# A causal attention and ternary MLP block on eight cores: unit order, masks of the maxima, and end chains

## The chip, the cores and the metric
The kernel runs on the 8 cores of one Trainium2 chip, every core on its own rows of the sequence, with no communication between cores. The metric is the device time in microseconds of the slowest core. Within a core, TensorE (PE) does matmuls into PSUM, VectorE (DVE) the reductions and most elementwise work, ScalarE (ACT) exponents and other functions, GpSimd (POOL) further elementwise work, and SyncE (SP) issues the DMAs.

## The reference
The input x has 2048 rows of 128. The block computes x + LN(attention(LN(x))) and then x + LN(ffn(LN(x))). Cut to what matters here:

```python
q = x @ Wq.T + bq; k = x @ Wk.T + bk; v = x @ Wv.T + bv      # 16 heads of 8, then rope on q and k
scores = jnp.einsum('bhqd,bhkd->bhqk', q, k) * scale + causal
attn = jax.nn.softmax(scores, axis=-1)
out = jnp.einsum('bhqk,bhkd->bhqd', attn, v).reshape(b, t, c) @ Wo.T + bo
x = x + layernorm(out)
h = silu(x_n @ w1.T * s1) * (x_n @ w2.T * s2)                 # x_n = layernorm(x); hidden width 512
h = gelu(h @ h1.T * s); h = gelu(h @ h2.T * s); y = h @ w3.T * s3
x = x + layernorm(y)
```

## The kernel before
Core c owns the rows c, c+8, c+16, ..., so 256 queries, in two halves of 128: j=0 (the first 1024 positions of the sequence) and j=1 (the last 1024). A half-sequence query needs keys only up to its own position, so a j=0 query sees at most 1024 keys and a j=1 query up to 2048. The 16 heads form four groups g of four heads.

A *unit* is one (g, j), so there are eight; the list `ORDER` gives their order. Each unit has two stages. In the first, row maxima: PE multiplies queries by 512 keys at a time into one PSUM bank of a ring of three (`MRING`), and DVE reduces the bank to one maximum per row (`max` entries). The contraction uses half of the rows of the array: p=0 rows 0 to 63, p=1 rows 64 to 127, each into its own bank. `pieces(u)` lists them: for a block t of 64 heads-by-queries rows and a chunk c of keys, c up to t; where c equals t the chunk is on the diagonal and a mask matmul (`masked`, bf16, 512 columns) is put into the bank first. A j=0 unit has 6 entries (4 of them masked), a j=1 unit 14 (4 masked). After the last, DVE reduces the partial maxima to one value per row, PE turns it (`neg`), and DVE writes the negated maximum into the queries, so that scores come out of PE already shifted. In the second stage, *slots* of 256 keys: `st` (scores, four short matmuls, L657), ACT's exponent (L892), on the diagonal two POOL selects (`cut`, L1004), and `pv` (the weighted sum of the values, eight column-tiled f32 products, 16 matmuls in the trace, L681). A short unit (j=0) has 4 slots and a long one (j=1) 8. Scores use two pairs of banks, `SRING`; five exponent tiles, `PRING`.

When a unit's weighted sum is complete, ACT copies it out (`o_copy`, L883). PE turns it (`norm`, L618), and DVE divides by the row sums (L1170, L1172). When all four units of a half j are normalized, its end chain can run: `aturn` (PE turns AT, DVE adds the value bias), `proj` (bias and projection by Wo on PE, statistics on DVE), a root on POOL (`y_root`, L1010), `ln1` (DVE adds the attention to x, statistics again), a second root, `ln2` (DVE forms the normalized rows and x1, the residual without its mean), and `turn` (PE turns the rows, DVE writes XT2 in a high and a low part). Every `neg`, `norm`, `aturn`, `proj` and `turn` takes a bank of the same ring of three as the maxima. The feed-forward network (L757, L765, L792) starts when both halves' XT2 stand and the ring is done.

The order on each engine is written by a planner in Python, `schedule()`, when the kernel is built: it keeps a clock for each engine, lists what can start (the next maximum, the next `st`, the next `pv`, the first of the waiting `turns`), and takes the one with the smallest start time plus a weight from `W`. Where PE would have a gap it adds placeholder matmuls (`fill`, L582, into a scores bank). DVE executes ring entries in ring order, and `ln1`, `ln2` where the planner put them; POOL has cuts, the splitting of the weights in `half`s, and roots, all in one queue in order. `DELAY` puts a unit's `neg` behind the first two maxima of the next unit. A `held` condition keeps ring entries out between `proj` of j=0, whose statistics read the bank itself, and its `ln1`.

Of the kernel before, what the change touches and what calls it, by code (L numbers as in the profile page):

```python
# [11 lines left out]
OWN = ROWS // P  # L12
# [32 lines left out]
MRING = 3  # L45
# [10 lines left out]
KEYS_PACKED = PACK["one_rows"].stop  # L56


ORDER = [(0, 0), (1, 0), (0, 1), (1, 1), (2, 1), (3, 1), (2, 0), (3, 0)]
KEYS_LOAD = [CH, T // OWN, T, T]  # L60
FIRST_UNITS = 1

# [1 line left out]
def key_slots(j):  # L64

    return HBLOCKS * (j + 1) // KPS
# [13 lines left out]

FILL_GAP = 0.15
DELAY = 2
SLOTS = [(u, g, j, kp) for u, (g, j) in enumerate(ORDER) for kp in range(key_slots(j))]
LAST_SLOT = [max(s for s, e in enumerate(SLOTS) if e[0] == u) for u in range(len(ORDER))]
CUTS = [s for s, (u, g, j, kp) in enumerate(SLOTS) if on_diagonal(j, kp)]
# [14 lines left out]
def norm_before(j):  # L100

    return max(u for u, o in enumerate(ORDER) if o[1] == j)

# [1 line left out]
VECTOR_ONLY = ("ln1", "ln2")  # L105


W = (0.44, 0, 1.347, 9.872, 0.088, 1.757, 6.326, 0, 3, 0.309, 0.111)


def schedule():
# [13 lines left out]
    turns = []  # L125
# [25 lines left out]
    def follow(e, end):  # L151
# [7 lines left out]
        elif kind == "ln2":  # L159
            turns.append((end + hop, ("turn", x)))  # L160

    while mx_at < len(FIRST):
        e = maxima[mx_at]
        pe.append(e)
        dve.append(e)
        if e[0] == "neg":
            neg_row[e[1]] = 0.0
            t["dve"] = neg_row[e[1]]
        ring += 1
        mx_at += 1  # L170
    free = [t["dve"]] * MRING
    later = []
    while pv < len(SLOTS) or turns or later:
# [3 lines left out]
            dve.append(e)  # L177
            follow(e, t["dve"])
        found = []
        held = ("proj", 0) in dve and ("ln1", 0) not in dve  # L180
        if turns and not held:
            found.append((max(turns[0][0], free[ring % MRING]), "turn"))
        if mx_at < len(maxima):
            e = maxima[mx_at]
            if e[0] == "max":
                found.append((free[ring % MRING], "max"))
            else:
                found.append((max(free[ring % MRING], max_end[e[1]] + hop), "max"))
# [22 lines left out]
        def urgency(f):  # L211

            beside = f[1] == "max" and maxima[mx_at][0] == "max" and last_max is not None
            start = max(f[0], last_max if beside else t["pe"])
            waits = {"turn": W[0], "max": W[1] if t["dve"] < start + W[2] else W[3],
                     "st": W[4] if t["act"] < start + W[5] else W[6], "pv": W[7] if st - pv >= W[8] else W[9]}
            return start + waits[f[1]] + W[10] * (form(f[1]) != mode)

# [10 lines left out]
        if kind == "max" and maxima[mx_at][0] == "max":  # L229
            e = maxima[mx_at]  # L230
            mx_at += 1
            start = max(ready, t["pe"] if last_max is None else last_max)
            if e[2] == e[3]:
                start += column * CH
            t["pe"] = max(start + column * CH, t["pe"] + 0.01)
            last_max = start if last_max is None else None
            t["dve"] = max(t["dve"], t["pe"] + hop) + bank
            free[ring % MRING] = t["dve"] + hop
            ring += 1
            pe.append(e)  # L240
            dve.append(e)
            max_end[e[1]] = t["dve"] + 0.2
            continue
# [52 lines left out]
for _e in DVE_ORDER:  # L296
    if _e[0] not in VECTOR_ONLY:
        RING_INDEX[_e] = _at
        _at += 1
RING_TILES = _at  # L300
LN_COUNT = {e: n + 1 for n, e in enumerate(e for e in DVE_ORDER if e[0] in ("proj", "ln1"))}
assert all(e[0] in VECTOR_ONLY for e in DVE_ORDER[DVE_ORDER.index(("proj", 0)) + 1:DVE_ORDER.index(("ln1", 0))])


def block_kernel(nc, x_in, own_in, pack_in, wo_in, cos_in, sin_in, maskb_in, bo_in, s3_in,
# [5 lines left out]
    with ctx:  # L311
# [203 lines left out]
        def _(pe):  # L515
# [68 lines left out]
            def masked(n, p):  # L584

                rows = slice(HALF * p, HALF * (p + 1))
                nc.tensor.matmul(ring_tile(n), maskb[rows, 0:P], maskb[rows, P:], start=True, stop=False)  # L587

            def ring_entry(e):
                n = RING_INDEX[e]  # L590
                if n >= MRING:
                    pe.wait_ge(ring_used, n - MRING + 1)
                kind, u, tile = e[0], e[1], ring_tile(n)
                if kind == "max":

                    _, _, t, c, p = e
                    g = ORDER[u][0]
                    if g == 0:
                        pe.wait_ge(kp_copied, c + 1)
                    else:  # L600
                        pe.wait_ge(kp_loaded[g][c * CH // KEYS_LOAD[g]], 16 * 6)
                    pe.wait_ge(q_set, PAIR * (ORDER[u][1] + 1))
                    rows = slice(HALF * p, HALF * (p + 1))
                    queries = QB[rows, g, t * MB:(t + 1) * MB, :, :].rearrange("p b h i -> p (b h i)")
                    if c == t:
                        pe.wait_ge(mask_loaded, 16)
                        masked(n, p)
                    last = nc.tensor.matmul(tile, queries, KP[rows, g, c * CH:(c + 1) * CH], start=(c < t), stop=True)  # L608
                elif kind == "neg":

                    pe.wait_ge(m_ready, u + 1)
                    for t in range(HMT):
                        last = nc.tensor.matmul(tile[:, t * P:(t + 1) * P], mx[:, t, :], identr[:, :],  # L613
                                                start=True, stop=True)
                elif kind == "norm":

                    pe.wait_ge(o_copied, u + 1)
                    last = nc.tensor.transpose(tile[:, 0:P], OT[:, u, :], ident)  # L618
                elif kind == "aturn":

                    pe.wait_ge(ring_used, RING_INDEX["norm", norm_before(u)] + 1)
                    last = nc.tensor.transpose(tile[:, 0:P], AT[:, u, :], ident)
                elif kind == "proj":
                    if u:
                        bias(u)
                    pe.wait_ge(ring_used, RING_INDEX["aturn", u] + 1)
                    last = nc.tensor.matmul(tile[:, 0:C], aT[:, u, :], wo[:, :], start=False, stop=True)
                else:
                    pe.wait_ge(x2n_ready, 2 - e[1])
                    last = nc.tensor.transpose(tile[:, 0:P], yn[:, e[1], :], ident)  # L630
                last.then_inc(ring_ready, 1)
# [397 lines left out]
        def _(dve):  # L1029
# [82 lines left out]
            def projected(j):  # L1112
                return yb[:, :] if j else ring_tile(RING_INDEX["proj", j])[:, 0:C]

            def entry(e):
                kind = e[0]
                if kind in VECTOR_ONLY:
                    j = e[1]
                    if kind == "ln1":

                        n = LN_COUNT["proj", j]
                        dve.wait_ge(y_rstd, n)
                        dve.wait_ge(own_loaded, 16)
                        nc.vector.scalar_tensor_tensor(out=Xown[:, j, :], in0=projected(j), scalar=rstd[:, n - 1:n],
                                                       in1=Xown[:, j, :], op0=ALU.mult, op1=ALU.add
                                                       ).then_inc(sum_ready if j else ring_used, 1)
                        nc.vector.tensor_tensor(shift[:, j:j + 1], mv[:, j, 0:1], rstd[:, n - 1:n],
                                                ALU.mult).then_inc(shift_ready, 1)
                        if j:
                            dve.wait_ge(sum_ready, 1)  # L1130
                        else:
                            dve.wait_ge(ring_used, RING_INDEX["proj", 0] + 1)
                        dve.wait_ge(shift_ready, OWN - j)
                        norm_stats(Xown[:, j, :], j, LN_COUNT[e])
                    else:
                        n = LN_COUNT["ln1", j]
                        dve.wait_ge(y_rstd, n)
                        nc.vector.tensor_scalar(yn[:, j, :], Xown[:, j, :], mv[:, j, 0:1], rstd[:, n - 1:n],
                                                ALU.subtract, ALU.mult).then_inc(x2n_ready, 1)
                        dve.wait_ge(shift_ready, OWN - j)  # L1140
                        nc.vector.tensor_scalar(x1[:, j, :], Xown[:, j, :], shift[:, j:j + 1], None,
                                                ALU.subtract).then_inc(x1_ready, 1)
                    return
                n = RING_INDEX[e]
                tile = ring_tile(n)
# [19 lines left out]
                elif kind == "norm":  # L1165
# [2 lines left out]
                    g, j = ORDER[u]  # L1168
                    heads = tile[:, 0:P].rearrange("p (h v) -> p h v", h=HG)
                    nc.vector.reciprocal(rec[:, u, :, :], heads[:, :, D:VW]).then_inc(rec_ready, 1)  # L1170
                    dve.wait_ge(rec_ready, u + 1)
                    nc.vector.tensor_tensor(  # L1172
                        AT[:, j, g * QUAD:(g + 1) * QUAD].rearrange("p (h d) -> p h d", h=HG), heads[:, :, 0:D],
                        rec[:, u, :, :].broadcast_to([P, HG, D]), ALU.mult).then_inc(ring_used, 1)
# [51 lines left out]
            firsts(4)  # L1226
            for e in DVE_ORDER[len(FIRST):]:
                entry(e)

            def hA_rest(m):  # L1230
                dve.wait_ge(hA_high, m + 1)
# [110 lines left out]
```

## Time and profile before

| | us |
|---|---|
| median of 3 runs (130.12 to 130.16) | 130.15 |
| the profiled execution, slowest core | 129.84 |
| its span on the profiled core (core 5; all cores 126.5 to 128.1) | 128.1 |
| PE busy in the span | 120.0 |
| DVE | 89.8 |
| ACT | 68.1 |
| POOL | 64.2 |

The span runs from the first to the last instruction of a core. A busy time is the time in which an engine worked on some instruction; ends of matmuls are modelled, and placeholders count as busy. The granted clock of TensorE was full (0.996 of 2.4 GHz, the mean of the profiled core). An idle stretch costs only where the engine is the one that the others wait for.

### The profile page before, as it was taken

The numbers are of one execution on the slowest core, as the hardware profiler recorded it, in microseconds if no ns is written. First come the engines' busy times: TensorE is split into PE (matmuls) and PEld (weight loads), VectorE is DVE, ScalarE is ACT, GpSimd is POOL, SyncE is SP. The second block draws the span as 40 slices with busy tenths as digits, with TensorE's granted clock in tenths as the row PEclk, the third lists the DMA queues.
The fourth block names the chain that finished last, engine by engine and source line by source line (L and its number), as shares of the span: only waits on it lengthen the run. The fifth ranks groups of instructions, "written<-read, shape, count | busy, mean of one in ns | idle before, by whom it ended". The sixth has DMA issues, their size and how long they took to land.

```text
span 128.1 us, 3665 instructions; the slowest of 8 cores (126.5 to 128.1 us)
## 1 busy us (share of the span) xinstructions
PE 120.0 (94%) x1416; PEld 84.8 (66%) x1416; DVE 89.8 (70%) x225; ACT 68.1 (53%) x122; POOL 64.2 (50%) x116
## 2 busy tenths in 40 slices
PE   5999987999899999999999999999999998999970
PEld 2444476367666855577777767887776545999960
DVE  0364699689889999989988989897424575813142
ACT  1444176963873610695685486687776100849130
POOL 8567615503318699985974986913443150000011
PEclk9999999999999999999999999999999999999998
DMA  2899996354447888432220000000000000000001
GB/s 72 149 260 162 259 220 204 58 77 104 124 131 123 159 174 143 113 121 91 87 82 0 5 0 5 0 8 0 5 0 5 0 0 5 0 0 0 0 5 41
DMA packets 5490, 9.59 MB, mean 75 GB/s; under 512 B 865, under 2 KB 2402, under 8 KB 5282
## 3 DMA queue, kind: packets, MB, share of 16 engines
q1 hardware_dynamic: 5474, 9.36, 31.6%
q8 instruction: 12, 0.20, 0.6%
q14 instruction: 4, 0.03, 0.1%
HBM read 6.86 MB, written 0.13 MB: 55 GB/s over the span
## 4 chain that ended last, share of the span: by engine, by line
PE 70%; DMA 7%; DVE 7%; ACT 5%; issue 4%; SPq 2%; POOLq 1%; POOL 0%; DVEq 0%; ACTq 0%
PE PS L681 14%; PE PS L608 12%; PE PS L657 9%; PE PS L765 9%; DMA X<-in_x 7%; PE PS L582 7%; ACT PR L892 5%; PE PS L587 4%; PE PS L534 3%; PE PS L757 3%; PE PS L613 2%; PE PS L575 2%; DVE K L1094 1%; DVE K L1085 1%; DVE K L1102 1%
## 5 line engine op out<-in xcount | busy, mean ns | idle before, releaser
L1151 DVE TENSOR_REDUCE mpart<-PS 128x1 f32<-128x512 f32 x80 | 50.1, 684 | 3.4 <-PE PS L608 3.0
L892 ACT ACTIVATE PR<-PS 128x1024 f32<-128x1024 f32 (+3 forms) x48 | 36.5, 812 | 19.3 <-PE PS L657 19.2
L608 PE MATMUL PS<-KP,QB 64*128 64x512 f32 x80 | 32.3, 523 | 0.1
L1004 POOL TENSOR_SCALAR_AFFINE_SELECT PR<-PR 128x64 f32<-128x64 f32 x64 | 14.6, 258 | 19.0 <-ACT PR L892 19.0
L657 PE MATMUL PS<-QB,KP 64*128 64x256 f32 (+3 forms) x192 | 22.1, 281 | 0.6 <-ACT PR L892 0.2
L582 PE MATMUL PS<-warm 128*128 128x512 bf16 x76 | 20.3, 402 | 1.4 <-POOL warm L928 1.4
L657 PEld LDWEIGHTS PS<-QB,KP 64*128 64x128 f32 x192 | 18.7, 185 | 4.1 <-ACT PR L892 2.8
L681 PE MATMUL PS<-PR,values 128*32 128x128 f32 (+7 forms) x768 | 21.3, 246 | 0.0
L681 PEld LDWEIGHTS PS<-PR,values 128*32 128x32 f32 x768 | 15.9, 109 | 5.1 <-issue 3.2
L1010 POOL TENSOR_TENSOR rstd<-var,nhalf 128x1 f32<-128x1 f32 x6 | 3.5, 587 | 24.6 <-DVE var L1110 24.6
L608 PEld LDWEIGHTS PS<-KP,QB 64*128 64x128 f32 x80 | 12.4, 189 | 4.6 <-issue 1.6
L582 PEld LDWEIGHTS PS<-warm 128*128 128x128 bf16 x76 | 7.6, 103 | 9.9 <-issue 2.7
L995 POOL TENSOR_SCALAR h_high<-h 128x512 fp32r<-128x512 f32 x8 | 11.9, 1493 | 0.0
L943 POOL TENSOR_TENSOR Klow<-K,Khigh 128x512 fp32r<-128x512 f32 x4 | 5.1, 1271 | 11.9 <-ACT Khigh L815 11.9
L991 POOL TENSOR_TENSOR h_low<-h,h_high 128x512 fp32r<-128x512 f32 x8 | 10.2, 1281 | 0.6
L587 PE MATMUL PS<-maskb 64*128 64x512 bf16 x32 | 10.4, 386 | 0.1
L1034 DVE BATCH_NORM_STATS2 stats<-X 128x6 f32<-128x128 f32 x16 | 3.5, 278 | 6.7 <-DMA X<-in_x 6.7
L534 PE MATMUL PS<-XT,pack 128*128 128x512 f32 x16 | 7.8, 611 | 0.1
L827 ACT ACTIVATE XN<-X,nmr,rstd 128x128 f32<-128x128 f32 x12 | 5.1, 484 | 4.6 <-DVE nmr L1048 4.6
L906 ACT ACTIVATE silu<-PS,pack 128x256 f32<-128x256 f32 x4 | 1.9, 475 | 9.2 <-PE PS L757 9.2
L948 POOL MEMSET KP<- 128x2048 f32 x3 | 5.4, 1803 | 1.4 <-DVE XN L1051 1.4
L938 POOL TENSOR_TENSOR rstd<-var,nhalf 128x4 f32<-128x4 f32 x4 | 4.0, 1012 | 3.1 <-DVE var L1041 2.9
(119 smaller groups left out, 175.2 us busy)
## 6 DMA issues: line engine op xcount, KB each, us to landing
h<-in_h SPq DMA_DIRECT2D x8, 256.0 KB, 2.7
X<-in_x SPq DMA_DIRECT2D x4, 256.0 KB, 8.1
cos<-in_cos SPq DMA_DIRECT2D x4, 256.0 KB, 8.9
sin<-in_sin SPq DMA_DIRECT2D x4, 256.0 KB, 8.1
KP<-Khigh SPq DMA_DIRECT2D x8, 128.0 KB, 3.8
w<-in_w SPq DMA_DIRECT2D x1, 512.0 KB, 7.4
KP<-Khigh SPq DMA_DIRECT2D x8, 64.0 KB, 2.3
KP<-Klow SPq DMA_DIRECT2D x4, 128.0 KB, 4.2
```

The costliest lines, as they stand in the source:

```text
L534: last = nc.tensor.matmul(PS[:, bank_of(k) + a, :], const("wk")[:, a * C:(a + 1) * C], XT[:, cols_of(k)], start=True, stop=True)
L582: nc.tensor.matmul(PS[:, bank, :], warm[:, 0:P], warm[:, :], start=True, stop=True)
L587: nc.tensor.matmul(ring_tile(n), maskb[rows, 0:P], maskb[rows, P:], start=True, stop=False)
L608: last = nc.tensor.matmul(tile, queries, KP[rows, g, c * CH:(c + 1) * CH], start=(c < t), stop=True)
L657: last = nc.tensor.matmul(PS[:, SBANK + PAIRS_G * (s % SRING) + p, at:at + blocks * PAIR_COLS], KP[rows, g, kt * P:(kt + 1) * P], QB[rows, ...
L681: last = nc.tensor.matmul(PS[SLOT * h:SLOT * (h + 1), OB, q0:P], values[:, first:first + SLOT], weights, start=(kt == 0), stop=(kt == HBLO ...
L765: return nc.tensor.matmul(PS[:, bank + m, 0:ROWS], weights[w][:, k, m * P:(m + 1) * P], inputs[x][:, k, :], start=(k == 0 and n == 0), sto ...
L892: nc.scalar.activation(PR[:, s % PRING, :, :, :].rearrange("p m (k b) c -> p (m k) (b c)", k=KPS)[:, :, 0:width], PS[:, bank:bank + PAIRS_ ...
L991: nc.gpsimd.tensor_tensor(parts[1][:, k, :], whole_w[:, k, :], parts[0][:, k, :], ALU.subtract).then_inc(w_split, 1)
L995: nc.gpsimd.tensor_scalar(parts[0][:, k, :], whole_w[:, k, :], 1.0, None, ALU.mult).then_inc(w_high, 1)
L1004: nc.gpsimd.affine_select(out=edge, in_=edge, pattern=[[0, PAIRS_G], [0, PAIR], [CORES, STEP]], base=CORES - 1, channel_multiplier=-1, com ...
L1151: nc.vector.tensor_reduce(dst, tile, AX.X, ALU.max).then_inc(ring_used, 1)
```

## The change
The order of the units becomes one short, four long, three short. From the sixth unit on (`SIDE_BY_SIDE_FROM = 5`), the masks for both row halves of a diagonal chunk are issued one after the other ahead of both products, after a wait for the second bank. The planner gets other weights, one of them new (`W[11]`), and a `level` for waiting end-chain steps: steps of j=0 and final turns first, other steps of j=1 next, norms of j=0 last, unless the last norm waits. Nothing of the ring comes between `proj` of j=0 and its `ln2`. The x1 of j=0 moves behind all planned entries of DVE, and the count that a norm waits for follows the new order.

```diff
-ORDER = [(0, 0), (1, 0), (0, 1), (1, 1), (2, 1), (3, 1), (2, 0), (3, 0)]
+ORDER = [(0, 0), (0, 1), (1, 1), (2, 1), (3, 1), (1, 0), (2, 0), (3, 0)]
...
+SIDE_BY_SIDE_FROM = 5
...
-W = (0.44, 0, 1.347, 9.872, 0.088, 1.757, 6.326, 0, 3, 0.309, 0.111)
+W = (0.405, 0, 4.317, 12.364, 0.087, 4.996, 10.85, 0, 3, 0.161, 0.109, 0.088)
...
+    def level(e):
+        if e[0] == "norm":
+            last = any(f[1] == ("norm", norm_before(0)) for f in turns)
+            return 1 if ORDER[e[1]][1] == 1 else 0 if last else 2
+        return 0 if e[1] == 0 or e[0] == "turn" else 1
...
-        held = ("proj", 0) in dve and ("ln1", 0) not in dve
+        held = ("proj", 0) in dve and ("ln2", 0) not in dve
         if turns and not held:
+            turns.sort(key=lambda f: (level(f[1]), f[0]))
             found.append((max(turns[0][0], free[ring % MRING]), "turn"))
         if mx_at < len(maxima):
             e = maxima[mx_at]
-            if e[0] == "max":
+            if e[0] == "max" and e[2] == e[3] and e[4] == 0 and e[1] >= SIDE_BY_SIDE_FROM:
+                found.append((max(free[ring % MRING], free[(ring + 1) % MRING]), "max"))
+            elif e[0] == "max":
                 found.append((free[ring % MRING], "max"))
...
-            waits = {"turn": W[0], "max": W[1] if t["dve"] < start + W[2] else W[3],
+            waits = {"turn": (0.0, W[11], W[0])[level(turns[0][1])] if turns else 0.0, "max": W[1] if t["dve"] < start + W[2] else W[3],
...
-            if e[2] == e[3]:
+            if e[2] == e[3] and (e[1] < SIDE_BY_SIDE_FROM or e[4] == 0):
                 start += column * CH
...
+NORM_COUNT = {e[1]: n + 1 for n, e in enumerate(e for e in DVE_ORDER if e[0] == "norm")}
...
                     if c == t:
                         pe.wait_ge(mask_loaded, 16)
-                        masked(n, p)
+                        if u < SIDE_BY_SIDE_FROM:
+                            masked(n, p)
+                        elif p == 0:
+                            masked(n, 0)
+                            if n + 1 >= MRING:
+                                pe.wait_ge(ring_used, n - MRING + 2)
+                            masked(n + 1, 1)
...
+            def shifted(j):
+                dve.wait_ge(shift_ready, OWN - j)
+                nc.vector.tensor_scalar(x1[:, j, :], Xown[:, j, :], shift[:, j:j + 1], None,
+                                        ALU.subtract).then_inc(x1_ready, 1)
...
-                        dve.wait_ge(shift_ready, OWN - j)
-                        nc.vector.tensor_scalar(x1[:, j, :], Xown[:, j, :], shift[:, j:j + 1], None,
-                                                ALU.subtract).then_inc(x1_ready, 1)
+                        if j:
+                            shifted(j)
...
-                    dve.wait_ge(rec_ready, u + 1)
+                    dve.wait_ge(rec_ready, NORM_COUNT[u])
...
             for e in DVE_ORDER[len(FIRST):]:
                 entry(e)
+
+            shifted(0)
```

## Rows read from the trace of the kernel before

**Rows 1.** Stretches: start:end, length, busy us (instructions) of PE, PEld, DVE, ACT, POOL; clock, DMA.
```profile
50.57:60.34 9.77, 9.53 (x134) 6.78 (x133) 9.18 (x18) 6.60 (x8) 7.94 (x11) 1.00 0.37 112
60.34:70.59 10.25, 10.25 (x198) 7.79 (x197) 9.25 (x17) 6.54 (x9) 7.57 (x14) 1.00 0.18 54
70.59:80.58 9.99, 9.85 (x174) 7.44 (x178) 9.16 (x16) 6.54 (x9) 8.21 (x11) 1.00 0.01 3
80.58:90.09 9.51, 9.51 (x202) 7.77 (x191) 7.52 (x15) 6.64 (x9) 4.81 (x14) 1.00 0.01 3
90.09:98.04 7.95, 7.66 (x200) 5.95 (x201) 2.86 (x15) 5.35 (x11) 3.83 (x17) 1.00 0.02 4
98.04:107.47 9.43, 9.03 (x44) 4.27 (x43) 6.31 (x29) 1.56 (x2) 2.34 (x4) 1.00 0.00 0
```

**Rows 2.** Instructions in time, start us, duration us: the first reductions of the stream.
```profile
36.18 3.68 DVE L1151 TENSOR_REDUCE mpart<-PS 128x1 f32<-128x512 f32 x6
```

**Rows 3.** The chain of waits: start us, us, what; near the end of the attention.
```profile
90.59 1.03 ACT PR L892
```

**Rows 4.** Instructions in time: the neg of the seventh unit.
```profile
85.62 0.42 DVE L1162 SCALAR_TENSOR_TENSOR QB<-PS,QB 128x256 fp32r<-128x256 f32 x1 [0.23 <-PE PS L613]
```

**Rows 5.** The chain of waits around 80 us: masks, their products, products without masks.
```profile
78.78 0.33 PE PS L587 x2
79.11 0.23 PE PS L608
...
80.93 0.43 PE PS L608 x2
```

**Rows 6.** Instructions in time from the last norms to the network, and a late root.
```profile
97.72 0.19 DVE L1172 TENSOR_TENSOR AT<-PS,rec 128x32 f32<-128x32 f32 x1
98.04 0.28 ACT L883 ACTIVATE OT<-PS 128x128 f32<-128x128 f32 x1 [1.20 <-PE PS L681]
98.26 0.35 DVE L1177 TENSOR_SCALAR aT<-PS,pack 128x128 f32<-128x128 f32 x1 [0.35 <-PE PS L622]
99.01 0.19 DVE L1172 TENSOR_TENSOR AT<-PS,rec 128x32 f32<-128x32 f32 x1
...
100.78 0.34 DVE L1177 TENSOR_SCALAR aT<-PS,pack 128x128 f32<-128x128 f32 x1
...
102.41 0.35 DVE L1124 SCALAR_TENSOR_TENSOR Xown<-yb,rstd,Xown 128x128 f32<-128x128 f32 x1
102.55 0.63 POOL L1010 TENSOR_TENSOR rstd<-var,nhalf 128x1 f32<-128x1 f32 x1 [1.02 <-DVE var L1110]
...
103.71 0.55 POOL L1010 TENSOR_TENSOR rstd<-var,nhalf 128x1 f32<-128x1 f32 x1 [0.53 <-DVE var L1110]
...
104.71 0.34 DVE L1138 TENSOR_SCALAR yn<-Xown,mv,rstd 128x128 f32<-128x128 f32 x1
...
105.24 0.14 PEld L630 LDWEIGHTS PS<-pack,yn 128*128 128x128 f32 x1
...
106.75 0.14 PEld L630 LDWEIGHTS PS<-pack,yn 128*128 128x128 f32 x1 [0.44 <-DVE XT_low L1190]
...
107.12 0.29 DVE L1188 CAST XT_high<-PS 128x128 fp32r<-128x128 f32 x1 [0.29 <-PE PS L630]
...
107.47 0.39 PE L757 MATMUL PS<-XT_high,w_high 128*128 128x256 f32 x1 [0.38 <-DVE XT_high L1188]
...
124.99 0.63 POOL L1010 TENSOR_TENSOR rstd<-var,nhalf 128x1 f32<-128x1 f32 x1 [0.34 <-DVE var L1110]
...
125.76 0.35 DVE L1259 SCALAR_TENSOR_TENSOR yn<-yn,rstd,x 128x128 f32<-128x128 f32 x1 [0.28 <-POOL rstd L1010]
```

**Rows 7.** Instructions in time: norms on PE, two together and one alone.
```profile
94.69 0.44 PE L618 MATMUL PS<-pack,OT 128*128 128x128 f32 x2
...
95.61 0.33 PE L618 MATMUL PS<-pack,OT 128*128 128x128 f32 x1
```

**Rows 8.** Instructions in time: the output copy of the last long unit.
```profile
92.20 0.28 ACT L883 ACTIVATE OT<-PS 128x128 f32<-128x128 f32 x1
```

More of the change, by code:

```diff
@@ L300 @@
 RING_TILES = _at
+NORM_COUNT = {e[1]: n + 1 for n, e in enumerate(e for e in DVE_ORDER if e[0] == "norm")}
+assert all(NORM_COUNT[u] < NORM_COUNT[norm_before(j)] or u == norm_before(j) for u, (g, j) in enumerate(ORDER))
 LN_COUNT = {e: n + 1 for n, e in enumerate(e for e in DVE_ORDER if e[0] in ("proj", "ln1"))}
```

## The prediction
> **What bounds the kernel now.** I read the busy time by stretch first, then the chain of waits, then the instructions in order of time around the end. The stretches [rows 1] are cut where the vector engine writes a unit's negated maxima into the queries ("neg"); the last cuts are the copy of the last unit's output (98.04) and the first matmul of the network (107.47). What the reader is to see: in the long units, 50.57 to 80.58, the vector engine is busy 9.2 of some 10 us and PE all of it (the ends of matmuls are modelled, so this is not PE at its peak), so the two are nearly balanced at 9.77, 10.25 and 9.99 us from neg to neg. In 80.58 to 90.09 (two short stages, 4.75 each) the vector engine falls to 7.52 of 9.51, and up to 98.04 it is nearly free (2.86 of 7.95): there PE and ScalarE's exponents finish eight slots. The chain of waits has two pieces in that stretch in which PE stands for one exponent of 1.03 us [rows 3], of which one stands for both. From 98.04 to 107.47 run the two end chains, j=1 and j=0, 9.43 us; the network behind them, 20.6 us, is not touched. So the time is a sum of three parts: the stream to the last weighted sum, the end chains, the network.
>
> **1. The order of the units: the early part.** The second unit becomes a long one. Nothing of it can be scored until its 14 maxima are in, and two of the next unit's stand ahead of the neg (DELAY). These are 16 reductions from 36.18 us on. Six back to back took 3.68 us [rows 2], 0.613 each, so 9.8 us, and with 0.2 for the rest the second neg stands at 46.2. PE has only the first unit's four slots in that time; the vector engine stays full. Then come three intervals of a long unit, for which I take the measured 9.77, 10.25 and 9.99 [rows 1]: the neg of the last long unit is at 76.2. Before, it is at 80.58, with one short unit less behind it. The keys of a group are wanted six reductions (3.7 us) earlier; I cost that at nothing, since in this stretch no engine stood for a transfer; a copy that landed late would cost its own delay, at most those 3.7.
>
> **2. The late part.** From the neg of the last long unit to the last output copy was 98.04 - 80.58 = 17.46 us. Now one short unit more lies in it: 4.75, the mean short stage. Bounds: 3.97 (half of 7.95, short units with no maxima beside them [rows 1]) and 5.04 (the first stage, 80.58 to 85.62 [rows 4]). I take 4.75, since maxima run beside two of the three. 76.2 + 17.46 + 4.75 = 98.4.
>
> **3. Masks for both banks at once.** In the last three units there are six diagonal pairs. In the chain the two masks of a pair took 0.33 us and the two products behind them 0.23; a pair without masks took 0.43 [rows 5]. The two masks are on different row halves; run side by side, at most half of the 0.33 goes, 1.0 us for six. By the difference (0.56 against 0.43) masks cost only 0.13 a pair, half of which is 0.4 for six. Below, there may be a loss: the first mask now waits for two free banks of three, so one reduction of 0.61 is left on the vector engine to cover PE's two steps, and what PE does first (scores, weighted sums) can make it late by some 0.3, 1.8 for six, less the 2.0 us of slack that it has in 80.58 to 90.09. Behind the waiting mask in PE's queue stand scores and sums, and ScalarE waits for those. I take -0.6, between the two readings: the last output copy at 97.8, 0.2 earlier than before. The planner's changed weights (maxima and scores are nearly never held back now) can move it either way: the vector engine's idle time of 60.34 to 80.58 is 1.8 us of 20.2, which bounds the gain, and I take as much for the loss and zero for the sum.
>
> **4. The end chains.** The j=1 units are now the second to fifth, so their chain (norm, turn of AT, projection, two layer norms, turn) can run beside the last two units. Behind the last copy j=0 alone is left. Its steps, from start to start [rows 6]: copy 98.04 to AT 99.01, 0.97; AT 97.72 to aT 98.26, 0.54; aT 100.78 to GpSimd's root 102.55, through projection and statistics, 1.77; the root's 0.63 and back to the vector engine (124.99 + 0.63 to 125.76) 0.14, so 0.77; the sum 102.41 to the second root 103.71, 1.30; its 0.55 and 0.14 back, 0.69; normalized rows 104.71 to the turn 105.24, 0.53; the turn 106.75 to the first matmul of the network 107.47, 0.72. Sum 7.29, and 0.1 for placeholder matmuls that overshoot their gap: 7.4 against 9.43, so -2.0. Moving x1 of j=0 behind the turn is worth nothing: the vector engine stood idle 0.29 us before its cast at 107.12 anyhow [rows 6], and later it waits for the first silu.
>
> **5. What the hidden chain costs where it goes.** On PE it is a turn, a bias, a projection and a turn, about 1.3 us at some 0.3 each; two exponent waits of 1.03 [rows 3] have room for them, so I count nothing; without that cover it is the 1.3. On the vector engine it is about 12 small instructions of 0.15 to 0.35, some 3.6 us; from 90 us on it has 5 us free. It waits twice for GpSimd's root (0.2 + 0.6 + 0.14, near 1 us) with whatever is planned behind it, and GpSimd's cuts, for which weighted sums wait, stand behind the root. I take 0.3, bounds 0 and 2.
>
> The trace has two norms together in 0.44 us and one alone in 0.33 [rows 7], so a step that comes alone costs 0.11 more than half a pair. The Trainium skill explains it and speaks against scattering them ("TensorEngine Tiling (Array Packing)", Key Properties): changing the tiling mode drains the array. With seven such places (four norms, turn, projection, turn) the sum would be 0.8 us higher by that rule, against my 0.
>
> **Sum.** 97.8 + 7.4 + 0.3 = 105.5 against 107.47: -2.0 us. The profiled execution took 129.84 us (span 128.1 and 1.7 around it), so 127.9; the median of the runs is 130.15, 0.3 above the profiled one, so 128.2.
>
> **Rivals.** (a) The hidden chain holds up the stream: slower. Its place is the vector engine's queue ahead of the last neg. The last long unit's output was copied at 92.20 [rows 8], 11.6 us after its neg; now that is 87.8, while the last neg is due at 76.2 + 3 x 4.75 = 90.5. So the chain may begin 2.7 us before the maxima are done. If its 3.6 us and two waits of 1 us go ahead of them, less 2.0 us of slack, the last neg slips 3.6 us: 131.8; a partial slip gives 130.5 to 131. It decides from a slip of 2 us on, where the end chain's gain is gone. For it: the planner weighs a j=1 step nearly as little as a score, and a diagonal pair that waits for two banks lets it by. Against it: maxima have weight 0. (b) The planner puts the j=1 chain behind everything, because maxima, scores and sums always win; then only the 0.2 of part 3 and a few tenths of order come: 129.7. For it: before, all of j=1's chain came at the very end, though its last unit was copied at 92.20 [rows 8]; against it: that step's weight was 0.44 and is now 0.088. (c) Maxima put first take out most of the vector engine's idle time, 1.8 us in two long intervals and 2.0 in the short ones; half of it reaches the end: 126.3. For it: that idle time exists; against it: PE is full there too.
>
> **How the numbers follow.** The forecast has 0.50 (127.2 to 129.2), (a) 0.20, (b) 0.17, (c) 0.13. Within 0.2% of before is 129.9 to 130.4, about what a measurement of this kernel can tell from no change: 0.07, mostly out of (b) and (a)'s small slips. Slower 0.21, faster 0.72. The range goes from 126.4, where the stronger half of (c) is left out, to 130.8, where the dearer half of (a) is.
>
> **What would show it.** The second neg near 46 us, the fifth near 76; the last output copy between 97 and 98.5; from there 7.4 us to the network, with j=1's roots on GpSimd before 97 us. Wrong if the last copy is after 99.8, if the vector engine waits for a root while maxima are due, or if j=1's chain still lies behind the last copy.

## The result and the profile after

The changed kernel takes 129.56 us (median of 6 runs, 129.51 to 129.97) against 130.16 for the kernel before (6 runs beside it): ratio 0.9958, interval 0.9940 to 0.9976. It is faster by 0.4%, 0.6 us, where 2.0 us and a time of 128.2 were forecast. The time lies in the stated range (126.4 to 130.8), but the gain is less than a third of the forecast one.

Stretches of the changed kernel, cut in the same way as [rows 1]: start:end, length, busy us (instructions) of PE, PEld, DVE, ACT, POOL; clock, share of the DMA engines, GB/s.

```profile
35.74:46.39 10.65, 10.23 (x107) 5.66 (x108) 10.26 (x18) 3.39 (x6) 7.90 (x13) 1.00 0.63 130
46.39:56.10 9.71, 9.52 (x134) 6.77 (x133) 9.18 (x17) 6.59 (x8) 7.73 (x11) 1.00 0.85 149
56.10:66.35 10.25, 10.25 (x197) 7.77 (x196) 9.24 (x17) 6.55 (x9) 7.53 (x14) 1.00 0.37 85
66.35:76.49 10.14, 10.14 (x175) 7.80 (x178) 9.43 (x18) 6.54 (x9) 8.15 (x12) 1.00 0.08 22
76.49:82.80 6.31, 6.08 (x130) 4.34 (x122) 5.02 (x14) 4.75 (x6) 4.56 (x6) 1.00 0.02 4
82.80:88.42 5.62, 5.62 (x134) 4.62 (x123) 4.36 (x10) 3.90 (x7) 2.39 (x11) 1.00 0.01 3
88.42:92.83 4.41, 4.11 (x90) 3.15 (x89) 3.35 (x10) 2.79 (x7) 1.94 (x9) 1.00 0.01 4
92.83:99.46 6.63, 6.48 (x158) 4.96 (x159) 3.16 (x15) 3.72 (x7) 3.62 (x15) 1.00 0.01 2
99.46:107.19 7.73, 7.10 (x33) 3.34 (x33) 4.34 (x20) 1.56 (x2) 1.66 (x3) 1.00 0.01 2
```

The second neg stands at 46.39, the long intervals are the old ones to within 0.15 us, and the neg of the last long unit is at 76.49. After it three short stages take 6.31, 5.62 and 4.41 us, where 4.75 each was expected. The last output copy falls at 99.46 instead of 97.8, and from there it is 7.73 us to the network instead of the 9.43 of before [rows 1]. The network itself is unchanged (20.6 us).

The three short stages and the rest up to the last copy have to be read together. In PE's order the changed kernel has the scores of 43 of the 48 slots ahead of the last neg, order_only (below) those of 40, so its short stages are longer and its last stretch is shorter (6.63 us against 7.96). What counts is the sum from the last long neg to the last copy: 22.97 us here, 22.32 in order_only.

Different profiled executions start their stream up to 1.05 us apart. So this table counts from each kernel's own first neg (35.63 before, 35.74 after), and gives in the last column what the runs measured. The names are those of the experiments below.

| kernel | last long neg | last neg | last copy | copy to network | network starts | ratio to before (interval) |
|---|---|---|---|---|---|---|
| before | 44.95 | 54.46 | 62.41 | 9.43 | 71.84 | 1 |
| forecast for after | 40.57 | 54.8 | 62.17 | 7.4 (and 0.3) | 69.87 | 0.985 |
| after | 40.75 | 57.09 | 63.72 | 7.73 | 71.45 | 0.9958 (0.9940 to 0.9976) |
| order_only | 40.47 | 54.83 | 62.79 | 9.43 | 72.22 | 1.0028 (1.0014 to 1.0042) |
| masks_apart | 40.75 | 57.12 | 63.74 | 7.73 | 71.47 | 0.9977 (0.9962 to 0.9991) |
| no_masks | 40.60 | 56.49 | 63.08 | 7.73 | 70.81 | 0.9936 (0.9913 to 0.9958) |
| root_last | 40.78 | 57.11 | 63.73 | 7.73 | 71.46 | 0.9964 (0.9947 to 0.9981) |
| chain_behind | 40.72 | 57.07 | 63.27 | 9.24 | 72.51 | 1.0044 (1.0018 to 1.0070) |
| norms_late | 40.62 | 57.56 | 64.29 | 7.73 | 72.02 | 1.0008 (0.9989 to 1.0027) |
| turn_early | 40.76 | 57.11 | 63.74 | 7.53 | 71.27 | 0.9947 (0.9931 to 0.9963) |
| turn_trim | 40.75 | 57.09 | 63.44 | 7.08 | 70.52 | 0.9924 (0.9900 to 0.9948) |
| trim_more | 40.77 | 57.11 | 63.46 | 7.08 | 70.54 | 0.9905 (0.9884 to 0.9926) |
| behind_scores | 40.76 | 57.09 | 63.73 | 7.53 | 71.26 | 0.9993 (0.9972 to 1.0015) |
| old_stream | 40.45 | 54.79 | 64.14 | 7.06 | 71.20 | 0.9970 (0.9954 to 0.9985) |
| spread_norms | 41.06 | 56.17 | 64.76 | 7.08 | 71.84 | 1.0016 (0.9999 to 1.0033) |

Where the intervals of two variants overlap, as those of the changed kernel and turn_trim just do, only the stages of their profiled executions separate them. Those are one execution each; kernels with the same orders agree in them to 0.03 us.

### The profile page after: what moved, and what is told of

Same layout as the page of the kernel before. It is cut to its first block, busy times and chain, and to the rows that moved or that the text cites. A ratio compares the mean times of both kernels' runs of the same rounds, so it can differ in the third digit from the quotient of the medians.

```text
span 127.8 us, 3658 instructions; the slowest of 8 cores (126.5 to 127.8 us)
## 1 busy us (share of the span) xinstructions
PE 119.6 (94%) x1410; PEld 84.0 (66%) x1415; DVE 89.6 (70%) x225; ACT 68.7 (54%) x122; POOL 64.2 (50%) x116
## 4 chain that ended last, share of the span: by engine, by line
PE 82%; DVE 7%; ACT 4%; issue 3%; POOL 1%; POOLq 1%; DVEq 0%; ACTq 0%
PE PS L594 14%; PE PS L699 14%; PE PS L626 12%; PE PS L675 10%; PE PS L783 9%; PE PS L546 6%; PE PS L599 4%; ACT PR L910 4%; PE PS L775 3%; DVE mpart L1173 2%; PE PS L631 2%; PE PS L587 2%; PE PS L575 2%; PE PS L537 1%; DVE K L1120 1%
## 5 line engine op out<-in xcount | busy, mean ns | idle before, releaser
L626 PE MATMUL PS<-KP,QB 64*128 64x512 f32 x80 | 30.5, 522 | 0.2
L675 PE MATMUL PS<-QB,KP 64*128 64x256 f32 (+3 forms) x192 | 20.4, 281 | 0.6 <-ACT PR L910 0.5
L675 PEld LDWEIGHTS PS<-QB,KP 64*128 64x128 f32 x192 | 17.3, 185 | 4.0 <-ACT PR L910 2.4
L626 PEld LDWEIGHTS PS<-KP,QB 64*128 64x128 f32 x80 | 11.6, 189 | 4.8 <-DVE mpart L1173 1.8
L599 PE MATMUL PS<-maskb 64*128 64x512 bf16 x32 | 9.0, 386 | 0.4 <-DVE mpart L1173 0.3
```

The lines of the kernel that those rows point to most:

```text
L675: last = nc.tensor.matmul(PS[:, SBANK + PAIRS_G * (s % SRING) + p, at:at + blocks * PAIR_COLS], KP[rows, g, kt * P:(kt + 1) * P], QB[rows, ...
```

## Experiments

**order_only.** The kernel before with the new `ORDER`, nothing else.

```diff
-ORDER = [(0, 0), (1, 0), (0, 1), (1, 1), (2, 1), (3, 1), (2, 0), (3, 0)]
+ORDER = [(0, 0), (0, 1), (1, 1), (2, 1), (3, 1), (1, 0), (2, 0), (3, 0)]
```

> The kernel before with the new order of the units and nothing else (old masks, old weights, end chains of both halves behind the last output copy as before). Theory S (the late part is full: a third short unit at the end costs more than the one at the beginning did): the last output copy falls at 99 us or later and the end chains take their old 9.4 us, so the time is 131.0 to 131.8. Theory W (the late part lost its time to single waits that came with the hidden chain and the planner's weights): the last copy is near 98, time within 0.4 of before, 130.0 to 130.5.

Measured: 130.28 us against 129.89, slower by 0.28%. Its stretches from the last long neg on, to be set against those of the changed kernel above:

```profile
76.08:81.14 5.06, 5.06 (x114) 4.17 (x105) 4.36 (x10) 3.94 (x5) 4.57 (x6) 1.00 0.02 3
81.14:86.07 4.93, 4.93 (x93) 3.99 (x93) 4.32 (x8) 2.70 (x5) 1.62 (x8) 1.00 0.02 5
86.07:90.44 4.37, 4.17 (x90) 3.31 (x90) 3.17 (x7) 2.67 (x5) 2.02 (x9) 1.00 0.00 0
90.44:98.40 7.96, 7.62 (x200) 5.90 (x201) 2.86 (x15) 5.35 (x10) 3.64 (x16) 1.00 0.02 4
```

The short stages are 5.06, 4.93 and 4.37, 4.79 on the mean. The last copy is at 98.40, which is what parts 1 and 2 of the prediction gave (98.4; part 3 adds the masks). Theory S falls. All seven norms that can run ahead of the last copy stand behind the last neg here, as in the kernel before. By itself the order costs 0.4 us; what the changed kernel lost beyond that came with something else.

**masks_apart and no_masks.** The orders of the changed kernel kept; in the first each mask stands ahead of its own product again, in the second the masks of the last three units are left out, so that the product starts the bank.

```diff
-                        if u < SIDE_BY_SIDE_FROM:
-                            masked(n, p)
-                        elif p == 0:
-                            masked(n, 0)
-                            ...
-                            masked(n + 1, 1)
+                        masked(n, p)                      # masks_apart
+                        if u < SIDE_BY_SIDE_FROM:         # no_masks
+                            masked(n, p)
```

> The changed kernel with its orders kept as planned, but each mask directly ahead of its own product again. If masks side by side are worth what I took (0.6 us), the time rises from 129.6 to 130.2; if PE has slack at the diagonal chunks or the wait for the second bank eats the gain, it stays at 129.5 to 129.7; if the wait costs more than the masks gain, it falls below 129.4.

> The changed kernel without any mask matmul in the maxima of the last three units (12 of the 32 mask matmuls left out; the maxima then cover a few keys that the causal mask forbids). It bounds what any arrangement of these masks can give. If masks on one row half already ran beside the products on the other, they cost PE 0.12 us a pair at most: the last output copy comes 0.3 to 0.8 us earlier, the time is 128.8 to 129.3. If they cost nothing even so, because exponents and the vector engine set the pace there, it stays at 129.4 to 129.6. If the prediction's reading were right (0.33 us of PE per pair), it would be 2 us less, 127.6.

Measured: masks_apart has the changed kernel's stages to 0.03 us and a time of 129.53 us. The same pair in time, first in the changed kernel, then in masks_apart (start us, duration us, engine, line, operation, out<-in, count):

```profile
86.56 0.39 PE L599 MATMUL PS<-maskb 64*128 64x512 bf16 x2
86.60 0.58 PE L626 MATMUL PS<-KP,QB 64*128 64x512 f32 x2
...
87.02 0.59 PE L675 MATMUL PS<-QB,KP 64*128 64x192 f32 x8
```

```profile
86.46 0.41 PE L599 MATMUL PS<-maskb 64*128 64x512 bf16 x2
86.50 0.60 PE L620 MATMUL PS<-KP,QB 64*128 64x512 f32 x2
86.92 0.59 PE L669 MATMUL PS<-QB,KP 64*128 64x192 f32 x8
```

In both, all four matmuls start within 0.07 us (the second mask at the same time as the first in the changed kernel, some 0.02 us later in masks_apart), the first product 0.04 us behind the first mask, and the next scores 0.46 us behind it. Written alternately, the four matmuls already overlapped. So they did in the kernel before, where a pair with masks is followed by a pair without:

```profile
78.72 0.39 PE L587 MATMUL PS<-maskb 64*128 64x512 bf16 x2
78.76 0.58 PE L608 MATMUL PS<-KP,QB 64*128 64x512 f32 x2
79.18 0.52 PE L657 MATMUL PS<-QB,KP 64*128 64x128 f32 x8
...
80.86 0.50 PE L608 MATMUL PS<-KP,QB 64*128 64x512 f32 x2
81.19 0.40 PE L657 MATMUL PS<-QB,KP 64*128 64x256 f32 x4
```

The next scores start 0.46 us after the first pair and 0.33 us after the second, so the masks cost 0.13. The chain's two pieces of about 0.33 (masks) and 0.23 (products), which [rows 5] has for before, are there in both kernels as well: they are one line's share of a common stretch and not the time of two masks one after the other. Without the masks altogether the last copy comes 0.64 us earlier (63.08), 0.11 for each of six pairs, close to the 0.13 of the start times. So 0.64 us was the whole price of these masks, and arranging them won none of it. Nor did the wait for a second bank cost anything, since masks_apart is without it and has the same stages.

**chain_behind.** The stream's orders kept, the chain of j=1 moved behind the last weighted sum again, on PE, DVE and POOL.

```diff
+move(PE_ORDER, [("aturn", 1)], ("norm", 7))
+move(PE_ORDER, [("proj", 1)], ("aturn", 0))
+move(DVE_ORDER, ...)    # aturn, proj, ln1, ln2 of j=1 likewise
+move(POOL_ORDER, [("rstd", 0)], ("rstd", 1))
```

> The changed kernel with the orders of its stream kept, but aturn, projection, root and both layer norms of j=1 moved behind the last weighted sum again, as in the kernel before. Theory P (the chain's steps cost PE their own time in the stream: aturn 0.13 us, bias and projection 0.87): the last output copy comes 0.6 to 1.0 us earlier than in the changed kernel (about 98.6 instead of 99.5), and the tail grows by some 2 us, so the time is 130.4 to 130.9. Theory W (the stream's own order by the new weights cost the 0.7 us): the last copy stays at 99.3 or later, and the time is 131.2 to 131.6.

Measured: last copy 0.45 us earlier (63.27 against 63.72), between what the two theories allowed (0.6 to 1.0, or 0.2 at most), tail 9.24, time 130.56. The chain costs 0.45 us in the stream and saves 1.51 behind it: 1.06 net. Most of the 0.45 arises between two groups of scores, first in the changed kernel, then in chain_behind:

```profile
94.04 0.71 PE L675 MATMUL PS<-QB,KP 64*128 64x256 f32 x8
...
95.19 0.45 PE L657 MATMUL PS<-bo,ones 1*128 1x128 f32 x2
95.58 0.49 PE L645 MATMUL PS<-wo,aT 128*128 128x128 f32 x2
...
96.11 0.44 PE L675 MATMUL PS<-QB,KP 64*128 64x128 f32 x4
```

```profile
93.52 0.71 PE L689 MATMUL PS<-QB,KP 64*128 64x256 f32 x8
...
95.21 0.44 PE L689 MATMUL PS<-QB,KP 64*128 64x128 f32 x4 [0.28 <-ACT PR L924]
```

It is 2.07 us from scores to scores with bias and projection between them, and 1.69 without, where PE waits for an exponent. The wait hides a part of the two steps, not all.

The other half of the surplus over order_only, 63.27 - 62.79 = 0.48, belongs to what is still different in the stream: the order of maxima, scores and sums, which follows the new weights, the new levels and the planner's condition of two free banks, and four norms of j=1 ahead of the last neg, where order_only has none.

**norms_late.** Norms of the second to fourth unit moved to directly ahead of the fifth unit's.

```diff
+move(PE_ORDER, [("norm", u) for u in (1, 2, 3)], ("norm", 4))
+move(DVE_ORDER, [("norm", u) for u in (1, 2, 3)], ("norm", 4))
```

> The changed kernel with the norms of the second, third and fourth unit moved from between the maxima to directly ahead of the fifth unit's norm. The stage after the fifth neg took 6.31 us in the changed kernel and 5.06 with the order of the units alone; two of these norms lie in it and take banks of the ring. If the norms are what makes it long, it falls to 5.1 to 5.5 us and the last copy comes 0.3 to 0.8 us earlier: 128.8 to 129.3. If it is the order of scores and maxima by the new weights, the stage stays above 5.8, and the time is 129.5 to 129.9, as four norms now stand ahead of the last neg.

Measured: the first short stage is 6.05 us, without its two norms 0.26 less but still 1 us longer than in order_only. It also holds the scores of five slots, where order_only has four in that stage: the new order makes it long. How much of that comes back later, as shorter work behind the last neg, this run does not tell. The stage with the four norms grows from 4.41 to 5.14, and the last copy comes 0.57 later; the time of 130.10 us is above both expectations.

**old_stream and spread_norms.** The stream of order_only, the norms and the chain of j=1 put in by hand. (In the orders below, st and pv are followed by the slot, norm and neg by the unit, all counted from 0.) In old_stream four norms stand together in the wait behind the last neg, the turn ahead of the scores of slot 43, the projection ahead of those of slot 46; in spread_norms three of the four norms stand singly behind earlier negs. Both have the order of turn_trim (below) behind the last copy, except for a few placeholders.

```diff
 old_stream (from the last neg)
+... st40 st41 pv38 pv39 norm1 norm2 norm3 norm4 st42 aturn1 st43 pv40 pv41 st44 st45 pv42 pv43 proj1 norm0 st46 norm5 st47 ...
 spread_norms
+norm1 behind neg3, norm2 behind neg5, norm3 behind neg6, norm4 ahead of st42, the rest alike
```

> The stream as the old weights plan it for the new order of units (as in order_only: last copy 98.40), masks one by one, but the norms and the chain of j=1 put by hand into the waits of PE behind the last neg, and the tail of turn_trim. Theory P: the chain's steps cost PE about 0.7 us there too, last copy at 99.1, tail 7.2, network at 106.3 and the time near turn_trim's, 128.6 to 128.9. Theory W: the waits for exponents cover them, the last copy stays at 98.4 to 98.6, and the time is 128.0 to 128.3.

> old_stream with the norms of the second, third and fourth unit taken out of the group of four ahead of a slot's scores and put singly behind a neg (the fourth, sixth and seventh), and the placeholder as in trim_more. Theory Q: the 0.5 us by which the group of four delayed those scores comes back, the single norms cost 0.1 each: last copy 0.3 to 0.6 us earlier than in old_stream, 128.8 to 129.1. Theory P: 129.3 to 129.5 as before.

Measured: old_stream's last copy is at 64.14, 1.35 us behind order_only's, though up to the last neg the two agree (54.79 and 54.83). Its 129.47 us are more than both theories allowed. The exponent waits did not cover the steps. Where it went, at the norms and the turn (old_stream):

```profile
91.98 0.55 PE L638 MATMUL PS<-pack,OT 128*128 128x128 f32 x3
...
92.81 0.33 PE L638 MATMUL PS<-pack,OT 128*128 128x128 f32 x1 [0.28 <-DVE AT L1192]
...
93.07 0.44 PE L677 MATMUL PS<-QB,KP 64*128 64x128 f32 x4
...
93.84 0.30 PE L642 MATMUL PS<-pack,AT 128*128 128x128 f32 x1 [0.34 <-DVE AT L1192]
94.07 0.41 PE L677 MATMUL PS<-QB,KP 64*128 64x64 f32 x4
```

The fourth norm waits for a bank of three (0.28), the turn waits for the vector engine's AT (0.34), and the scores behind each wait with it: 2.17 us from the pair of scores at 90.90 to the next at 93.07, where in the kernel before, with two norms between them, it was 1.68 (89.98 to 91.66). Single norms are no cure: spread_norms gets 0.76 us back behind the last neg (9.35 to 8.59) and loses 1.38 ahead of it, as each stage with a norm is 0.35 to 0.57 longer. Its 130.10 us, too, are more than both theories allowed:

```profile
76.75:81.81 5.06, 5.06 (x113) 4.13 (x102) 4.36 (x10) 3.93 (x5) 4.58 (x6) 1.00 0.02 3
81.81:87.09 5.28, 5.28 (x94) 4.09 (x93) 4.51 (x10) 2.72 (x5) 1.63 (x8) 1.00 0.02 5
87.09:91.86 4.77, 4.55 (x91) 3.41 (x92) 3.36 (x10) 2.67 (x5) 2.02 (x9) 1.00 0.00 0
91.86:100.45 8.59, 8.11 (x201) 6.32 (x203) 3.37 (x17) 5.55 (x10) 4.18 (x17) 1.00 0.01 4
```

The second row is 5.28 against 4.93 in order_only, the third 4.77 against 4.37, and the long interval with the first norm (66.19 to 76.75) 10.56 against 9.99.

**root_last.** The first root behind the last cuts.

```diff
+POOL_ORDER.remove(("rstd", 0))
+POOL_ORDER.insert(POOL_ORDER.index(("cut", 47)) + 1, ("rstd", 0))
```

> The changed kernel with the first root of j=1 behind the last two cuts on GpSimd instead of between the last four and two. In the trace the root ran 97.21 to 97.76 and the last cuts only from 97.76, though their exponents were done at 97.2 and 97.6; the last two weighted sums wait for them. Theory W: the last output copy comes 0.3 to 0.5 us earlier, and the time falls to 129.1 to 129.3. Theory S: the placeholders and turns around it absorb it, or the first layer norm of j=1 then holds up the last norm on the vector engine, and the time stays at 129.5 to 129.7 or rises.

Measured: last copy 63.73, tail 7.73, 129.57 us: nothing. From the first neg, the last cuts came 0.44 us earlier (61.58 against 62.02) and PE's next sums no earlier (62.67 and 62.66).

**turn_early, turn_trim, trim_more.** First the last turn of j=1 ahead of the last layer norm of j=0; then six placeholders fewer; then one more.

```diff
+PE_ORDER.insert(PE_ORDER.index(("proj", 0)) + 1, ("turn", 1))      # both taken out of their old places
+DVE_ORDER.insert(DVE_ORDER.index(("ln2", 0)), ("turn", 1))
+# turn_trim: no placeholder ahead of pv46 and pv47, four fewer ahead of turn 0
+# trim_more: two instead of three ahead of aturn 0
```

> The changed kernel with the last turn of j=1 placed before the last layer norm of j=0 (on PE right behind the projection of j=0, on the vector engine between its two layer norms) instead of between that norm and the turn of j=0. In the trace the two casts of j=1 stand at 106.32 to 106.94 right ahead of those of j=0; with them gone the network starts 0.5 us earlier: 129.0 to 129.1, if PE's placeholders leave the turn its place. If the vector engine's wait for the root (0.66 us) does not cover the two casts, or the 19 placeholders behind it end as late as before, it stays at 129.4 to 129.6.

> The early turn of j=1 as in turn_early, and six placeholder matmuls fewer: the two between the last weighted sums and four ahead of the turn of j=0, for which PE came at 106.22 though its rows were ready at 105.58. Expected: that turn at 105.7, 0.5 us off the tail, and 0 to 0.3 off the last sums, which waited for cuts as well: 128.6 to 128.8, 0.9925 of the kernel before. If the placeholders only filled waits, 129.2.

> turn_trim with one placeholder less ahead of the turn of j=0's attention, which came 0.34 us behind AT where 0.17 was seen before. Expected: 0.1 to 0.2 us off turn_trim's 128.67, 128.5; or nothing, if the turn waits for the queue and not for the placeholders.

Measured: 129.26 (between its two expectations), 128.67 and 128.66 us. In the changed kernel the casts of j=1 stood right ahead of those of j=0 (time, changed kernel):

```profile
105.36 0.35 DVE L1161 TENSOR_SCALAR yn<-Xown,mv,rstd 128x128 f32<-128x128 f32 x1 [0.66 <-POOL rstd L1028]
106.01 0.27 PE L648 MATMUL PS<-pack,yn 128*128 128x128 f32 x1
...
106.32 0.29 DVE L1210 CAST XT_high<-PS 128x128 fp32r<-128x128 f32 x1 [0.61 <-PE PS L648]
106.33 0.27 PE L648 MATMUL PS<-pack,yn 128*128 128x128 f32 x1
106.65 0.29 DVE L1212 TENSOR_TENSOR XT_low<-PS,XT_high 128x128 fp32r<-128x128 f32 x1
106.85 0.28 DVE L1210 CAST XT_high<-PS 128x128 fp32r<-128x128 f32 x1
```

Moved into the wait for the root they cost nothing there, but the network gained only 0.2 us (tail 7.53), because PE's placeholders ended late. In turn_early the rows were ready at 105.58 and the turn ran at 106.22:

```profile
105.24 0.34 DVE L1165 TENSOR_SCALAR yn<-Xown,mv,rstd 128x128 f32<-128x128 f32 x1
...
106.22 0.27 PE L652 MATMUL PS<-pack,yn 128*128 128x128 f32 x1
```

In turn_trim it ran 0.15 us after they were ready, the tail is 7.08, and the last copy came 0.3 earlier without the placeholders between the last sums:

```profile
105.75 0.35 DVE L1177 TENSOR_SCALAR yn<-Xown,mv,rstd 128x128 f32<-128x128 f32 x1
...
106.25 0.30 PE L664 MATMUL PS<-pack,yn 128*128 128x128 f32 x1 [0.22 <-DVE yn L1177]
```

The seventh placeholder was worth nothing. These two variants beat both kernels: 0.9924 and 0.9905 of before.

**behind_scores.** trim_more with the chain's steps behind the scores in PE's queue.

```diff
+move(PE_ORDER, [("aturn", 1)], ("pv", 40))
+move(PE_ORDER, [("proj", 1)], ("pv", 44))
+move(DVE_ORDER, [("proj", 1)], ("norm", 6))
+move(POOL_ORDER, [("rstd", 0)], ("rstd", 1))
```

> trim_more with the turn and the projection of j=1 moved in PE's queue from ahead of a slot's scores to behind them (aturn ahead of the 41st weighted sum, projection ahead of the 45th), the root behind the last cuts. Theory Q (a chain step costs not by its own PE time but by holding the scores behind it, for whose exponents the last sums then wait): the stage from the last neg to the last copy gets 0.3 to 0.7 us shorter: 128.0 to 128.3. Theory P (PE is full, its time is the same wherever it stands): within 0.15 of trim_more. Against both: the first layer norm of j=1 is now about 0.9 us later and may hold up the last norm on the vector engine, then it is slower than trim_more.

Measured: 129.85 us, slower. The last copy is 0.27 later than in trim_more, where theory Q wanted it earlier, so theory Q falls; theory P's 0.15 is missed too. What came is the third case that was named. The tail is 7.53, since the first layer norm of j=1 now sits on the vector engine when the last norm comes:

```profile
100.28 0.30 PE L667 MATMUL PS<-pack,OT 128*128 128x128 f32 x1
...
101.09 0.17 DVE L1223 RECIPROCAL rec<-PS 128x4 f32<-128x4 f32 x1
```

0.81 us from the norm to its reciprocal instead of the 0.33 of trim_more: the small steps of j=1's chain hold up an entry of the other half, as in rival (a), though here behind the stream. The stages account for 0.72 us of the 1.2 us by which this variant is slower than trim_more; the rest stays unexplained.

## Why the prediction missed its size

The direction was right. The step that failed most is part 3: of the 0.6 us for masks side by side nothing came, and the new planning, put at zero, cost some 0.5. The others are sizes: the hidden chain and the tail were each priced too low. Point by point, counted from the first neg:

- **Part 1, the early part**: 40.57 forecast, 40.75 measured for the last long neg. Right to 0.2 us. Most of that goes with the norms: with those of the second to fourth unit moved it is 40.62 (norms_late).
- **Part 2, a third short stage of 4.75**: right for the order by itself. order_only has 62.79 for the last copy, the sum without part 3 gives 98.4 - 35.63 = 62.77.
- **Part 3, masks, -0.6**: wrong, measured 0.0 (masks_apart). I took the pieces of the chain in [rows 5] for times one after the other. Their start times in the trace of before, 78.72 and 78.76, say that masks and products overlapped already. My lower reading, 0.13 a pair, was the true price of the masks themselves (no_masks, 0.11), but it is no gain for putting them side by side.
- **Part 3, the new weights, 0**, with 1.8 us allowed either way: the new planning and the norms that it puts ahead of the last neg cost 0.48 together (chain_behind against order_only). That is inside the bounds, but the zero was only their middle and not read from the new order.
- **Part 5, the hidden chain, 0.3**, measured 0.45 on the last copy (chain_behind). I had let two waits of 1.03 us for exponents [rows 3] cover its 1.3 us on PE. They cover part of it: from the scores at 94.04 to those at 96.11 it took 2.07 us with bias and projection between them, against 1.69 without (chain_behind). root_last shows that the root ahead of the cuts, which I had feared, costs nothing.
- **Part 4, the tail, 7.4**: measured 7.73. Each step from the copy to the rows of j=0 was right to 0.2 us, and they sum to 5.90 where my steps gave 6.04. What was missed is the last one, from j=0's rows to the network: 1.25 forecast, 1.83 measured. `held` now reaches to `ln2` of j=0 and so lets j=1's turn come only behind it, right ahead of j=0's own turn, although its rows were ready at 101.72; I had read the line and not drawn the order from it. Moving that turn gave back 0.20 (turn_early). The placeholders ahead of the turns end late as well: taking out four of them gave 0.45 more (turn_trim), where I had put 0.1 for all placeholders of the tail.

Summed: 0.02 for parts 1 and 2 (62.79 against 62.77), 0.60, 0.48, 0.15 and 0.33 are 1.58 us, by which the network started later than forecast (71.45 against 69.87). The 0.2 of the early part lies within the 0.48.

The steps scattered through the stream had an estimate of their own in the prediction, 0.8 us for seven places, which I set aside. The measured surplus of the stream over order_only, 0.93 us, is near it, but that does not bear the estimate out, since an unknown part of the 0.93 is the changed order of scores and maxima. The runs that only regroup norms point both ways: taking them apart made the last copy 0.62 us later (spread_norms against old_stream), and putting them together made it 0.57 us later (norms_late). spread_norms shows a single norm among maxima to cost 0.35 to 0.57 us. How much of that is PE's own, how much the bank of the ring and the vector engine's 0.4 us, no run here separates. The Trainium skill ("TensorEngine Tiling (Array Packing)", Key Properties) says that changing the tiling mode drains the array. No run here shows the drain by itself.

Of the rivals, (a) did not happen as described: j=1's roots ran at 97.21 and 99.92, behind the last neg at 92.83, and with its turn, projection and layer norms moved away the last neg stood where it was (57.07 and 57.09 from the first, chain_behind). But four norms of that chain did go ahead of the last neg, which came 2.3 us later than in order_only, with three slots' scores more issued by then. (b) did not happen: turn, projection and the first root ran ahead of the last copy. Nor did (c): from the third to the fifth neg the vector engine was idle for 1.7 us (20.39 less 9.24 and 9.43), against 1.8 in the two long intervals that (c) named. Of the forecast's own tests the second and the fifth neg fit; the last copy, 99.46, came later than the 98.5 allowed, and the two roots were due before 97 us and missed it by 0.2 and 2.9.

What stays open: which part of the new planning costs the 0.48, the weights, the levels, the condition of two free banks or the norms that moved, as they were not changed one at a time.

## What to carry to other kernels

Before a gain is booked for making two operations overlap, look at their start times: a chain of waits divides a shared stretch among lines, and its pieces look like a sequence. A chain that is moved from the tail into a full stream is not free because waits exist there: here it gave 1.5 us and took 0.45, and each norm put alone among maxima took 0.35 to 0.57. And when a planner's rule for what may stand where is changed, write the resulting order of the last few steps out by hand; here two casts and a few placeholder matmuls in that order were worth about as much as the whole change (0.9958 to 0.9924).

## What the runs showed of the hardware

Masks and products on the two row halves of the array all started within 0.07 us, although the program alternated mask, product, mask, product; grouping them changed no start by more than that (0.46 us to the next scores in both). A norm, a full-array turn of 128 columns that takes PE 0.33 us, lengthened a stage of row- and column-tiled work by 0.35 to 0.57 us, the wait for a bank and the vector engine's part included (spread_norms against order_only). Norms in a row took PE 0.33, 0.44 and 0.55 us for one, two and three.
